# Attention and feed-forward block: both heads' score blocks together, pairs three steps behind, weight loads split

### What does this kernel compute?

```python
def xattn(tokens, context):                    # 16 heads of 16
    Q, K, V = split(tokens @ Wq), split(context @ Wk), split(context @ Wv)
    scores = einsum('bhnd,bhmd->bhnm', Q, K) * HEAD_DIM ** -0.5
    out = einsum('bhnm,bhmd->bhnd', softmax(scores), V)
    return merge(out) @ Wo + bo
def ffn(x):                                    # integer weights / 127, hidden 768
    return (silu(x @ wg.T) * (x @ wu.T)) @ wd.T
x = x + xattn(layernorm(x), ctx)               # x (16, 256, 256), ctx (16, 256, 192)
x = x + ffn(layernorm(x))
```

### What does the change do?

In a step both heads' blocks (raw scores and pair scores) are issued one after the other, and the transposes of the maxima follow them, where they stood between the two. The pair scores run three steps behind the raw scores, with four copies of the augmented queries for three; what is placed by the lag (values, way out of the first batch) moves one step later, and the loop has one more step. Of the weights, the first is loaded as before, the second and third once the second batch's query stack has landed. GpSimd squares and sums two weights for three; the third one's largest magnitude is found on VectorE.

```diff
-AUGS = 3
+AUGS = 4
-SQ_STEPS = 3 + 2 + 2
+SQ_STEPS = 2 + 1 + 2
-LAG = 2
+LAG = 3
...
-            def load_weights(places, loaded, count):
+            def load_weights(places, loaded, count, ahead=None):
 
                 for n in range(3):
                     src = (wg, wu, wd)[n].rearrange("(k p) n -> p k n", p=P)
+                    if ahead is not None and n == 1:
+                        pool.wait_ge(ahead, 16 * 3)
                     pool.dma_start(places[n], src).then_inc(loaded[n], count)
...
-                for n in range(3):
+                for n in range(2):
                     flat = w16[n][:].rearrange("p k n -> p (k n)")
...
-            load_weights([w[:] for w in w16], w16_loaded, 16)
+            load_weights([w[:] for w in w16], w16_loaded, 16, q_stacked[1])
...
+            def largest_down():
+
+                dve.wait_ge(w16_loaded[2], 16)
+                nc.vector.tensor_reduce(largest[:, 1:2], w16[2][:].rearrange("p k n -> p (k n)"), AXX, ALU.max,
+                                        apply_absolute_value=True).then_inc(largest_found, 1)
+
...
+                nc.vector.tensor_scalar(too_large[:, 1:2], largest[:, 1:2], INT_EXACT, None, ALU.is_ge).then_inc(flags_made, 1)
...
                 if s == 1:
                     second_q_low()
+            largest_down()
             first_residual()
             flag_weights()
...
-                if LAG <= s < STEPS + 1:
+                if LAG <= s < END - 1:
                     exp_pair(s - LAG)
...
                             score_max(s, e, h)
                         if pair:
                             score_pair(s - LAG, 1 - e, h)
-                    if e == 0 and 0 < s <= STEPS:
-                        transpose_max(s - 1)
+                if 0 < s <= STEPS:
+                    transpose_max(s - 1)
```

More of the change, by code:

```diff
@@ L108, in block_program @@
         w_sq = sb("w_sq", [P, 3, DK * FF], F32)
-        largest = sb("largest", [P, 1], F32)
-        too_large = sb("too_large", [P, 1], F16)
+        largest = sb("largest", [P, 2], F32)
+        too_large = sb("too_large", [P, 2], F16)
         w_large = sb("w_large", [1, 1], I32)
@@ L427, in copy_pv @@
                 nc.vector.tensor_copy(o_t[0][:, n, :], bank(PV_BANK[n])[:, 0:N]).then_inc(pv_copied, 1)
+            def largest_down():
+                dve.wait_ge(w16_loaded[2], 16)
+                nc.vector.tensor_reduce(largest[:, 1:2], w16[2][:].rearrange("p k n -> p (k n)"), AXX, ALU.max,
+                                        apply_absolute_value=True).then_inc(largest_found, 1)
             def flag_weights():
                 dve.wait_ge(squares_done, SQ_STEPS)
-                nc.vector.tensor_reduce(largest[:], w_sq[:, 0, 0:SQ_COLS], AXX, ALU.max).then_inc(largest_found, 1)
-                dve.wait_ge(largest_found, 1)
-                nc.vector.tensor_scalar(too_large[:], largest[:], INT_EXACT ** 2, None, ALU.is_ge).then_inc(flags_made, 1)
+                nc.vector.tensor_reduce(largest[:, 0:1], w_sq[:, 0, 0:SQ_COLS], AXX, ALU.max).then_inc(largest_found, 1)
+                dve.wait_ge(largest_found, 2)
+                nc.vector.tensor_scalar(too_large[:, 0:1], largest[:, 0:1], INT_EXACT ** 2, None, ALU.is_ge)
+                nc.vector.tensor_scalar(too_large[:, 1:2], largest[:, 1:2], INT_EXACT, None, ALU.is_ge).then_inc(flags_made, 1)
             def divide(b, t):
@@ L476, in count_flags @@
                 dve.wait_ge(flags_counted, 1)
-                nc.vector.tensor_reduce(w_large[:], banks[0:1, FLAG_BANK, 0:1], AXX, ALU.max).then_inc(flag_set, 1)
+                nc.vector.tensor_reduce(w_large[:], banks[0:1, FLAG_BANK, 0:2], AXX, ALU.max).then_inc(flag_set, 1)
             def hidden(b, f):
@@ L861, in count_flags @@
                 pe.wait_ge(pair_exp, STEPS - 1)
-                nc.tensor.matmul(banks[0:1, FLAG_BANK, 0:1], ones16[:], too_large[:], start=True,
+                nc.tensor.matmul(banks[0:1, FLAG_BANK, 0:2], ones16[:], too_large[:], start=True,
                                  stop=True).then_inc(flags_counted, 1)
```

### What does the profiler show before the change?

One profiled execution on the slowest core, in us unless ns is written; L12 is line 12 of the kernel. 1 busy time (PEld: TensorE's weight loads), 2 busy tenths in 40 slices (PEclk: granted clock), 3 DMA queues, 4 the chain that ended last, 5 costly groups with the idle time before them and its releaser, 6 DMA issues.

```text
span 79.8 us, 1570 instructions; the slowest of 8 cores (77.3 to 79.8 us)
## 1 busy us (share of the span) xinstructions
PE 69.3 (87%) x587; PEld 46.3 (58%) x587; DVE 49.8 (62%) x111; ACT 41.4 (52%) x81; POOL 34.7 (43%) x41
## 2 busy tenths in 40 slices
PE   1999999979996996799999998978999799999800
PEld 1999878845732332334544552536888487888300
DVE  4444158762687898488899579430839772594720
ACT  0800351351369998398669667767271373365300
POOL 5933006103992499999999802000030936000000
PEclk9999999999999999999999999999999999999997
DMA  0799823334599999100000000000000000030022
GB/s 0 236 228 243 255 89 95 102 99 163 78 103 106 170 232 159 15 8 0 4 0 0 4 0 8 0 0 0 8 0 0 0 0 0 0 131 8 0 72 67
DMA packets 5672, 5.36 MB, mean 67 GB/s; under 512 B 544, under 2 KB 4768, under 8 KB 5664
## 3 DMA queue, kind: packets, MB, share of 16 engines
q1 hardware_dynamic: 4000, 3.48, 15.0%
q0 software_dynamic: 1328, 1.18, 12.1%
q10 hardware_dynamic: 336, 0.59, 2.6%
HBM read 4.33 MB, written 0.52 MB: 61 GB/s over the span
## 4 chain that ended last, share of the span: by engine, by line
PE 63%; DMA 12%; ACT 7%; DVE 5%; issue 3%; SPq 3%; POOL 2%; DVEq 0%; POOLq 0%; ACTq 0%
DMA q_stack<-q_l 12%; PE banks L884 9%; PE banks L906 8%; PE banks L744 7%; PE banks L898 5%; PE banks L816 5%; PE banks L854 5%; PE banks L702 5%; PE banks L713 4%; PE banks L829 3%; PE banks L758 3%; SPq L210 3%; PE banks L725 2%; PE banks L761 2%; DVE xn L380 2%
## 5 line engine op out<-in xcount | busy, mean ns | idle before, releaser
L420 DVE TENSOR_REDUCE neg_max<-banks 128x2 f16<-128x512 f32 x32 | 20.9, 694 | 7.3 <-PE banks L744 6.8
L595 ACT ACTIVATE probs<-banks 128x1024 f32<-128x1024 f32 x16 | 16.4, 1026 | 1.2 <-PE banks L778 1.2
L744 PE MATMUL banks<-k_stack,q_stack 64*128 64x256 f16 x64 | 12.0, 274 | 2.2 <-DMA q_stack<-q_l 1.2
L778 PE MATMUL banks<-q_aug,k_stack 64*128 64x256 f16 x64 | 12.1, 274 | 0.4 <-ACT q_aug L589 0.4
L589 ACT ACTIVATE q_aug<-banks 128x256 f16<-128x256 f32 x16 | 6.1, 384 | 9.3 <-PE banks L761 9.2
L294 POOL TENSOR_TENSOR w_sq<-w_sq 128x1536 f32<-128x1536 f32 (+2 forms) x4 | 9.7, 2417 | 0.3
L884 PE MATMUL banks<-xt_h,w 128*128 128x256 f16 x48 | 9.2, 273 | 0.5 <-DVE xt_l L451 0.5
L294 POOL TENSOR_TENSOR w_sq<-w 128x1536 f32<-128x1536 f16 x3 | 8.2, 2747 | 3.0 <-DMA w<-in_wg 2.5
L884 PE MATMUL banks<-xt_l,w 128*128 128x256 f16 x48 | 9.2, 273 | 0.0
L816 PE MATMUL banks<-probs,v_pad 128*32 128x256 f32 x128 | 9.0, 387 | 0.0
L744 PEld LDWEIGHTS banks<-k_stack,q_stack 64*128 64x128 f16 x64 | 3.5, 94 | 8.9 <-DVE neg_max L420 3.9
(11 more groups left out here) (77 smaller groups left out, 107.7 us busy)
## 6 DMA issues: line engine op xcount, KB each, us to landing
x<-in_x SPq DMA_DIRECT2D x2, 256.0 KB, 5.9
out<-x SPq DMA_DIRECT2D x4, 128.0 KB, 2.1
ctx_f<-in_ctx_t ACTq DMA_DIRECT2D x2, 192.0 KB, 5.9
w<-in_wg POOLq DMA_DIRECT2D x1, 384.0 KB, 7.7
w<-in_wu POOLq DMA_DIRECT2D x1, 384.0 KB, 9.8
w<-in_wd POOLq DMA_DIRECT2D x1, 384.0 KB, 12.7
wq_f<-in_wq SPq DMA_DIRECT2D x1, 256.0 KB, 5.9
wo_f<-in_wo SPq DMA_DIRECT2D x1, 256.0 KB, 7.9
```

The lines of the kernel that those rows point to most:

```text
L420: nc.vector.tensor_reduce(neg_max[s % NEG_MAXES][:, :, HALF * e], bank(MAX_BANK[e]).rearrange("q (h k) -> q h k", h=NT), AXX, ALU.max, neg ...
L595: nc.scalar.activation(probs[b][:, p].rearrange("k e j q -> k e (j q)"), banks[:, first:first + 2, :], ACT.Exp).then_inc(pair_exp, 1)
L744: last = nc.tensor.matmul(bank(MAX_BANK[e])[:, N * h:N * (h + 1)], q_stack[b][half(e), column(b, p), P * h:P * (h + 1)], k_stack[b][half(e ...
L778: last = nc.tensor.matmul(bank(SCORE_BANK[s % 2] + e)[:, N * k:N * (k + 1)], k_stack[b][half(e), column(b, p), P * k:P * (k + 1)], q_aug[s ...
```

### What were the times without the change?

| what | value |
|---|---|
| time, median of 3 | 82.14 us (82.12 to 83.41) |
| profiled execution, its own time | 81.65 us |
| its span, slowest core | 79.8 us (cores 77.3 to 79.8) |
| TensorE busy | 69.3 us (87%) |
| VectorE busy | 49.8 us (62%) |
| ScalarE busy | 41.4 us (52%) |
| GpSimd busy | 34.7 us (43%) |
| chain that ended last: TensorE, DMA, ScalarE, VectorE | 63%, 12%, 7%, 5% |

### What was expected?

The prediction took TensorE to set the pace where the change acts, with VectorE close behind. It summed 82.14 - 1.2 (wait) - 0.9 (order) + 0.9 (lag) to 80.9 us, range 79.9 to 81.9.

### Faster or slower?

Run time went down by 2.8%.

The changed kernel takes 79.72 us (median of 4, 79.55 to 80.19) against 82.78 us for the kernel before on the same chip (median of 4, 82.12 to 83.63): a ratio of 0.9715 with a 95% interval of 0.9644 to 0.9785. The ratio compares executions in the faster of two states of the chip only, and two of these four of the kernel before (83.41 and 83.63 us) were in the slower one. Against the 82.14 us of the first runs it is 2.42 us less.

A forecast was written before the change was run, and what follows sets the result against it.

The forecast's parts named there:

- The wait: TensorE's one wait of 1.2 us, for the second batch's query stack, is removed by the split load: about 1.2 us gained.
- The new order: One of four hand-overs per step goes, at most 0.1 us in each of 16 steps: 0.9 us gained for all.
- The longer lag: Last output projection (1.13 us) and a pair-score block (some 0.4 us) move past the last maxima, partly repaid: 0.9 us lost.
- The reduction: New VectorE reduction over 1,536 elements, 1.7 to 2.0 us, falls where VectorE waits for the later projection: costs nearly nothing.
- The other side: VectorE paces all second-batch steps; loop returns only 1.2 us, while projection, extra block and reduction delay second normalisation: 83.4 us.

### Why was the prediction right in direction and too small?

The kernel became faster, as forecast, but by 2.42 us (82.14 to 79.72) where 1.24 was forecast, and 79.72 us lies 0.18 us under the low end of the range, 79.9. Faster by over 2% had been given a chance of 0.3. The sum was 1.2 us for the wait and 0.9 for the new order, less 0.9 for the longer lag and nothing for the new reduction. In the traces it is 1.30 for the wait, 0.83 for the order and 0.04 gained by the lag and the reduction together: the step that failed is the loss by the lag.

**Main cause.** On the slowest core two gains add up. The wait for the second batch's query stack is gone: 13.54 us from step 1 to step 8, the first step that uses it, on a core that waited, 12.24 on one that did not, so 1.30 us. And every core, that wait left aside, goes from step 1 to the feed-forward part in 32.81 instead of 33.68 us, 0.87 us less, nearly all of it from issuing both heads' blocks together: with the transposes alone put back between them it takes 33.64. Together that is 2.17 us; the slowest core of the trace after also began step 1 0.18 us earlier, and its span is 2.3 us shorter. That the wait is a matter of the three weight loads was shown by taking the split out of the changed kernel alone: 82.07 us, no faster than before, and in its traced execution (83.80 us, the longest of 11) TensorE waited 0.8 to 3.0 us for the stack on five cores.

**The wait (forecast 1.2 us): right.** It measured 1.30 on the core that was slowest. The last part of the second batch's query stack had landed 9.7 us after issue with three weight loads beside it, while a part of a key stack of the same 128 KB, issued just ahead of these loads, landed in 2.1; with one load beside it, 6.5 us. The Trainium skill, page "DMA: Bandwidth & Descriptors", section "Issuing engines are not separate DMA queues", says that DMAs of the sync and GpSimd queues run on the same 16 engines and interleave; the landing times agree. What the forecast didn't see is that only four of the eight cores waited, 0.9 to 1.2 us each; a trace of core 3 would have shown nothing to gain here. The metric is the slowest core: with 1.30 us off core 4's span of 79.8 us, core 5, which had not waited, would be the slowest at 78.9 us, 0.85 us less. With the later weight loads alone the kernel took 81.01 us against 81.95, 0.94 us less, a cost of 0.51 us for the reduction included.

**The new order (forecast: one change between score blocks and full-array matmuls fewer in each of 16 steps, up to 0.1 us each, 0.9 us for all): right in size, wrong in mechanism.** With the old order put back alone the kernel took 80.69 us, and 0.83 us more from step 1 to the feed-forward part. But a full step, with raw scores and pair scores in it, gained almost nothing: 1.55 us before, 1.52 after, because the second head's block now stands sooner before a bank that VectorE is still reducing; waits of that kind went from 11 to 21. From step 8 to step 16 the new order even takes 0.19 us more (13.89 against 13.70). What it gives stands where a step holds only one kind of block. There the old order ran one head's two matmuls in one half of the array, then the transposes, then the other head's; the new order runs both heads at once, 0.56 us where it took 0.97, in step 1 and again behind the last maxima. Of the 0.41 us, 0.32 is the second head's block, which now takes no time of its own, and 0.09 the change that was forecast. That two such places come to the sum forecast for 16 steps is luck. The Trainium skill, page "TensorEngine Tiling (Array Packing)", section "Key Properties", says that different tiles run matmuls in parallel and that a change of the tiling mode drains the engine. The trace agrees with the first (0.33 us for four matmuls as for two) and fits the second (0.21 us from the last score block to the transposes where 0.11 separates two score blocks). The forecast used the second effect and overlooked the first.

**The longer lag (forecast: 0.9 us lost, since VectorE's pace lets the loop repay only a part of the work that moves behind it): this step failed.** The work that moves was sized rightly: one projection of 1.13 us and one pair block of 0.4 us were forecast, and in two kernels that leave the new reduction out and differ only in the lag, the stretch from step 16 to the feed-forward part grew by 1.56 us (6.20 to 7.76). But the loop repaid nearly all of it, 1.46 us (26.52 to 25.06): 0.88 before step 8 and 0.58 after it. So from step 1 to the feed-forward part the lag cost 0.10 us (32.72 to 32.82) and not 0.9. Steps 2 and 3 alone gave 0.77 us; two waits of TensorE for VectorE's reductions there, 0.52 and 0.80 us long, were 0.46 and 0.21 with the longer lag. Why these waits shrink was not taken apart.

**The reduction (forecast 1.7 to 2.0 us long, costing nearly nothing, since VectorE waits there for the moved projection): right.** It took 1.74 us and ended 0.64 us before the projection it hides behind; without it the changed kernel took 79.90 us, no less. It is the lag that hides it: with a lag of two it costs 1.39 us, 80.91 us with it and 79.62 without. By itself the lag gains nothing. The forecast booked the lag as a loss and the reduction as free, and put no price on the reduction without the lag.

**The other side (VectorE paces the second batch, 83.4 us): little of it came.** VectorE is busy 9.4 of 10 us there, but so is TensorE, and the second half of the loop gave 0.72 us where 1.13 us of work had left it. The reduction delayed nothing, and the loop before step 8 gave 1.08 us, more than the 0.93 by which the stretch behind step 16 grew.

That the reduction's exposure at lag two is smaller with the old order (0.51 us) than with the new one (1.39) is read from the stretches; a wait of 0.39 us for ScalarE's copy of the maxima in the old order, there without the reduction too, may cover a part of it. This was not taken apart.

### What carries over to other kernels?

When the metric is the slowest of several cores, look for a DMA wait on all of them before pricing it, and price it again for the kernel as changed: with faster work ahead of it the same wait grew here from 1.2 to 3.0 us at most. In this kernel the blocks of the two halves of the array overlapped where no full-array matmul stood between them (0.56 us against 0.97), so look first at the steps where half of the array has no partner. Parts of a change that look like costs may carry others: a longer lag that gains nothing itself can open the gap in which a new operation hides.

### What did the runs show of the hardware?

In the changed kernel without the split, where all three weight loads go out at once, the last 128 KB of the second batch's query stack landed 7.5 to 10.4 us after issue, depending on the core, within one execution (83.80 us, the longest of 11), and TensorE waited 0 to 3.0 us at the same step. On the core that waited longest TensorE's clock was lower after the wait; busy time by stretch of that core (TensorE first, granted clock third from the end):

```profile
30.00:33.50 3.50, 0.49 (x10) 0.16 (x4) 0.54 (x1) 1.12 (x2) 2.22 (x2) 0.96 0.67 104
33.50:36.50 3.00, 3.00 (x26) 1.28 (x23) 1.72 (x3) 1.30 (x2) 2.92 (x2) 0.50 0.04 8
36.50:40.00 3.50, 3.50 (x44) 1.34 (x41) 3.13 (x6) 2.60 (x4) 3.34 (x3) 0.98 0.00 0
```

After 3.01 us without work the granted clock was 0.50, the level of 1.2 GHz, for some 3 us, and back at 0.98 after that. Steps 8 to 16 took 15.14 us there against 13.90 on core 0 of the same execution, so the wait cost 1.24 us beyond itself. The core that waited 2.5 us kept a mean granted clock of 0.995. This is one execution and was not tried further.
